# Node blocks of 224 in place of 192 in a graph-attention kernel, with crowded blocks' surplus edges done in two shared tiles

## The diff under test

A block has 224 nodes (112 partitions), which makes 447 blocks and 112 groups. The 128 edge slots of a block stay. For each block the kernel counts the slots that hold the same node as the last slot (`margin`). A block with more than 128 edges lists its edges past the slots together with the margin, so that every listed node has all its edges on the list. The listed edges of all blocks are numbered in one row; the first 256 go into two tiles of 128. After the last group GpSimd gathers their sources, destinations, features and rows; the two tiles go through transposes, products, softmax (an equality mask of destinations, 128 x 256 a tile) and layer norm, one step in each of the drain's steps, and one row a node is scattered to the output after all stores. Only blocks whose list passes 256 go to `repair`.

```diff
@@ -19,7 +19,7 @@
 P = 128
 N_NODES, N_EDGES, F, FE = 100000, 50000, 64, 32
 FV = F + FE
-NPB = 192
+NPB = 224
 PW = NPB // 2
 NW = -(-N_NODES // NPB)
...
 NWP = 5 * WC
 RE = 400
 RQ = N_EDGES // RE
+OT = 2
+NO_NODE = 2 * N_NODES
 BIG = 1.0e30
...
@@ -455,6 +529,14 @@
                     edge_features(q // 2 - 1)
                 if isinstance(q, int) and q == RING - 1:
                     sp.wait_ge(s_wef_out, 80)
+                if isinstance(q, int) and q == 3:
+                    sp.wait_ge(s_margin, 1)
+                    sp.dma_start(margin_scratch.rearrange("(c p) -> p c", c=5), margin[:],
+                                 allow_slow_non_contiguous=True).then_inc(s_margin_out, 16)
+                if isinstance(q, int) and q == 5:
+                    sp.wait_ge(s_margin_out, 16)
+                    sp.dma_start(margin_row[:], margin_scratch.unsqueeze(0).to_broadcast([P, NWP])
+                                 ).then_inc(s_margin_row, 16)
                 load(q + 1, (j + 1) % RING)
                 m = q - 13
@@ -522,6 +605,35 @@
                                             ).then_inc(s_gath[j], 16)
             quads(pool, step, NQ - 1)
 
+            pool.wait_ge(s_o_edge, 1)
+            for t in range(OT):
+                pool.indirect_dma_start(out=o_dst_i[:, t:t + 1], out_offset=None, in_=dst.unsqueeze(1),
+                                        in_offset=bass.IndirectOffsetOnAxis(ap=o_edge[:, t:t + 1], axis=0)
+                                        ).then_inc(s_o_dst, 16)
+                pool.indirect_dma_start(out=o_src[:, t:t + 1], out_offset=None, in_=src.unsqueeze(1),
+                                        in_offset=bass.IndirectOffsetOnAxis(ap=o_edge[:, t:t + 1], axis=0)
+                                        ).then_inc(s_o_src, 16)
+            for t in range(OT):
+                pool.indirect_dma_start(out=o_v[:, t, F:FV], out_offset=None, in_=ef,
+                                        in_offset=bass.IndirectOffsetOnAxis(ap=o_edge[:, t:t + 1], axis=0)
+                                        ).then_inc(s_o_ef, 16)
+            pool.wait_ge(s_o_dst, 16 * OT)
+            for t in range(OT):
+                pool.indirect_dma_start(out=o_x[:, t, :], out_offset=None, in_=x,
+                                        in_offset=bass.IndirectOffsetOnAxis(ap=o_dst_i[:, t:t + 1], axis=0)
+                                        ).then_inc(s_o_x, 16)
+            pool.wait_ge(s_o_src, 16 * OT)
+            for t in range(OT):
+                pool.indirect_dma_start(out=o_v[:, t, 0:F], out_offset=None, in_=x,
+                                        in_offset=bass.IndirectOffsetOnAxis(ap=o_src[:, t:t + 1], axis=0)
+                                        ).then_inc(s_o_vx, 16)
+            pool.wait_ge(s_o_out, 1)
+            all_stored(pool)
+            for t in range(OT):
+                pool.indirect_dma_start(out=out, out_offset=bass.IndirectOffsetOnAxis(ap=o_row_i[:, t:t + 1], axis=0),
+                                        in_=o_out[:, t, :], in_offset=None, bounds_check=N_NODES - 1,
+                                        oob_is_err=False).then_inc(s_o_store, 16)
+            pool.wait_ge(s_o_store, 16 * OT)
 
             def fix(g):
                 pool.wait_ge(s_where, g + 1)
@@ -593,6 +705,18 @@
                     act.wait_ge(s_soft, k * 6 + 3)
                     ge(act, s_col, k)
                     nc.scalar.activation(weight[:], shifted[:], ACT.Exp).then_inc(s_exp, 1)
+                if isinstance(q, int) and q == NQ + 4:
+                    act.wait_ge(s_o_tr, 1)
+                    nc.scalar.copy(o_vt[:].rearrange("p t e -> p (t e)"), o_vt_ps)
+                    nc.scalar.copy(o_xt[:].rearrange("p t e -> p (t e)"), o_xt_ps).then_inc(s_o_cp, 1)
+                if isinstance(q, int) and q == NQ + 7:
+                    act.wait_ge(s_o_max, 1)
+                    nc.scalar.activation(o_weight[:], o_drop[:], ACT.Exp).then_inc(s_o_exp, 1)
+                if isinstance(q, int) and q == NQ + 9:
+                    act.wait_ge(s_o_var, 1)
+                    nc.scalar.activation(o_ln[:], o_moments[:, :, 1], ACT.Ln, bias=eps_col[:]).then_inc(s_o_ln, 1)
+                    act.wait_ge(s_o_ln, 1)
+                    nc.scalar.activation(o_rstd[:], o_ln[:], ACT.Exp, scale=-0.5).then_inc(s_o_ln, 1)
             quads(act, step, NQ - 1 + 13)
 
@@ -685,7 +809,8 @@
                     ge(pe, s_cp, q)
                     for w in range(4):
                         nc.tensor.transpose(vt_ps[:, w, :], v_sb[:, j, w, :], ident[:])
-                    pe.wait_ge(s_x[j], i * 16 + 16)
+                    rows = NW - 4 * (NQ - 1) if isinstance(q, int) and q == NQ - 1 else 1
+                    pe.wait_ge(s_x[j], i * 16 + 16 * rows)
                     for w in range(4):
                         last = nc.tensor.transpose(xt_ps[:, w, :], x_sb[:, j, w, :], ident[0:PW, 0:PW])
                     last.then_inc(s_tr, 1)
@@ -704,8 +829,51 @@
                                                 y2[:, (j - 9) % 2, w, :, :].rearrange("p j f -> p (j f)"),
                                                 start=False, stop=(w == 3))
                     last.then_inc(s_h, 1)
+                if isinstance(q, int) and q == NQ + 3:
+                    pe.wait_ge(s_parts, 4 * NQ)
+                    pe.wait_ge(s_o_key, 1)
+                    for t in range(OT):
+                        last = nc.tensor.transpose(o_key_ps[:, t * P:(t + 1) * P], o_wide[:, t, :], ident[:])
+                    last.then_inc(s_o_key_row, 1)
+                if isinstance(q, int) and q == NQ + 4:
+                    pe.wait_ge(s_cp, NQ)
+                    pe.wait_ge(s_o_ef, 16 * OT)
+                    pe.wait_ge(s_o_vx, 16 * OT)
+                    pe.wait_ge(s_o_x, 16 * OT)
+                    for t in range(OT):
+                        nc.tensor.transpose(o_vt_ps[:, t * P:(t + 1) * P], o_v[:, t, :], ident[:])
+                    for t in range(OT):
+                        last = nc.tensor.transpose(o_xt_ps[:, t * P:(t + 1) * P], o_x[:, t, :], ident[:])
+                    last.then_inc(s_o_tr, 1)
+                if isinstance(q, int) and q == NQ + 5:
+                    pe.wait_ge(s_o_cp, 1)
+                    for t in range(OT):
+                        nc.tensor.matmul(o_prod_ps[:, t, 0:F], o_vt[:, t, :], edge_w[:, 0:F], start=True, stop=True)
+                        nc.tensor.matmul(o_prod_ps[:, t, F:F + 1], o_vt[:, t, :], edge_w[:, F:F + 1],
+                                         start=True, stop=False)
+                        nc.tensor.matmul(o_prod_ps[:, t, F:F + 1], o_xt[:, t, :], attn_dst[0:F, 0:1],
+                                         start=False, stop=True)
+                        nc.tensor.matmul(o_prod_ps[:, t, F + 1:2 * F + 1], o_xt[:, t, :], node_w[0:F, 0:F],
+                                         start=True, stop=False)
+                        last = nc.tensor.matmul(o_prod_ps[:, t, F + 1:2 * F + 1], ones3[:, 0:P], bias3[:, 0:F],
+                                                start=False, stop=True)
+                    last.then_inc(s_o_prod, 1)
+                if isinstance(q, int) and q == NQ + 6:
+                    pe.wait_ge(s_o_logit, 1)
+                    for t in range(OT):
+                        last = nc.tensor.transpose(o_logit_ps[:, t * P:(t + 1) * P], o_wide[:, t, :], ident[:])
+                    last.then_inc(s_o_logit_row, 1)
+                if isinstance(q, int) and q == NQ + 8:
+                    pe.wait_ge(s_ycp, NQ)
+                    pe.wait_ge(s_o_yw, 1)
+                    for t in range(OT):
+                        for u in range(OT):
+                            last = nc.tensor.matmul(o_z_ps[:, t, 0:F + 1], o_mask[:, u, t * P:(t + 1) * P],
+                                                    o_yw[:, u, :], start=(u == 0), stop=(u == OT - 1))
+                    last.then_inc(s_o_z, 1)
             quads(pe, step, NQ - 1 + 9)
 
+            pe.wait_ge(s_o_out, 1)
             pe.wait_ge(s_cp, NQ)
             pe.wait_ge(s_parts, 4 * NQ)
             pe.wait_ge(s_r, NQ)
@@ -842,10 +1011,14 @@
             done(nc.vector.scalar_tensor_tensor(parity[:, :, 1], pair_col[:], -2.0, local_col[:],
                                                 ALU.mult, ALU.add))
             nc.vector.tensor_scalar(parity[:, :, 0], parity[:, :, 1], -1.0, 1.0, ALU.mult, ALU.add)
+            done(nc.vector.tensor_tensor(like_last[:], local[:], local[:, :, P - 1:P].to_broadcast([WC, 5, P]),
+                                         ALU.is_equal))
+            nc.vector.tensor_reduce(margin[:], like_last[:], AX.X, ALU.add).then_inc(s_margin, 1)
             def chunk_table(n):
 
                 if n == 1:
                     dve.wait_ge(s_first_row, 16)
+                    dve.wait_ge(s_margin_row, 16)
                     nc.vector.memset(ones_row[:], 1.0)
                     nc.vector.tensor_copy(begin[:], first_row[:, 0:NW])
```

(191 more changed lines are left out.)

## The program it belongs to

```python
h_src, h_dst = x[src], x[dst]
e = h_src @ attn_w[0, :64] + h_dst @ attn_w[0, 64:] + attn_b[0]
e = where(e >= 0, e, 0.2 * e)
m = h_src @ proj_w[:, :64].T + edge_attr_32 @ proj_w[:, 64:].T
e_exp = exp(e - segment_max(e, dst)[dst])
alpha = e_exp / segment_sum(e_exp, dst)[dst]
z = segment_sum(alpha[:, None] * m, dst)
out = layernorm(x + relu(concatenate([x, z], 1) @ apply_w.T + apply_b))
```

## The kernel as it stood

| what | before |
|---|---|
| median of the timed runs | 879.68 us |
| the profiled execution: time / span | 876.77 us / 874.9 us |
| TensorE matmul (PE) busy | 704.2 us, 80% |
| VectorE (DVE) busy | 635.8 us, 73% |
| GpSimd (POOL) busy | 580.2 us, 66% |
| ScalarE (ACT) busy | 557.7 us, 64% |
| granted TensorE clock, mean | 0.896 |
| bytes moved by DMA | 111.04 MB, mean 127 GB/s |
| chain that ended last | POOL 56%, issue 21%, PE 9%, DVE 5%, DMA 5% |

### Its profile

One profiled execution on the slowest core, in us unless ns is written; L12 is line 12 of the kernel. 1 busy time (PEld: TensorE's weight loads), 2 busy tenths in 40 slices (PEclk: granted clock), 3 DMA queues, 4 the chain that ended last, 5 costly groups with the idle time before them and its releaser, 6 DMA issues.

```text
span 874.9 us, 22360 instructions
## 1 busy us (share of the span) xinstructions
PE 704.2 (80%) x6062; PEld 635.1 (73%) x6062; DVE 635.8 (73%) x3173; ACT 557.7 (64%) x1637; POOL 580.2 (66%) x561
## 2 busy tenths in 40 slices
PE   3155579998898999899899988999998998996311
PEld 2054468988898988898788888888888987985201
DVE  4334347878786987877787887887887888689745
ACT  0012113887686887787787877877876876787800
POOL 2576457777777777777777777777777777750010
PEclk9557559999998999999999999999999999899755
DMA  2798895656555655555555555555565665441200
GB/s 22 202 194 236 236 248 134 142 126 128 127 128 111 143 126 127 125 126 129 125 126 120 133 126 129 127 128 127 132 133 118 139 139 128 103 110 47 64 9 2
DMA packets 210251, 111.04 MB, mean 127 GB/s; under 512 B 87515, under 2 KB 200248, under 8 KB 209048
## 3 DMA queue, kind: packets, MB, share of 16 engines
q1 hardware_dynamic: 192056, 82.86, 38.4%
q0 software_dynamic: 18112, 27.35, 16.8%
HBM read 74.98 MB, written 35.16 MB: 126 GB/s over the span
## 4 chain that ended last, share of the span: by engine, by line
POOL 56%; issue 21%; PE 9%; DVE 5%; DMA 5%; ACT 2%; POOLq 1%; DVEq 0%; SPq 0%
POOL v_sb L519 55%; DMA v_sb<-in_x,src_now 2%; ACT out_sb L587 2%; PE bank L699 2%; PE bank L703 1%; PE bank L649 1%; DMA win_src_i<-in_src,start_i 1%; PE bank L687 1%; PE bank L654 1%; DVE stats L987 1%; PE bank L690 1%; POOL win_ef L494 1%; PE bank L696 0%; PE bank L629 0%; POOL win_src_i L500 0%
## 5 line engine op out<-in xcount | busy, mean ns | idle before, releaser
L519 POOL DMA_INDIRECT v_sb<-in_x,src_now x524 | 556.6, 1062 | 166.7 <-issue 157.3
L587 ACT ACTIVATE out_sb<-r_sb,shift,rstd 96x64 f32<-96x64 f32 x1048 | 360.1, 428 | 0.0
L699 PE MATMUL bank<-node_w,xt_sb 128*96 128x128 f32 x1048 | 218.7, 292 | 0.0
L703 PE MATMUL bank<-y,hot 128*96 128x128 f32 x1048 | 210.7, 284 | 7.5 <-DVE y L953 7.5
L566 ACT COPY vt_sb<-bank 96x512 f32<-96x512 f32 x131 | 76.2, 582 | 198.2 <-PE bank L690 196.0
L987 DVE BATCH_NORM_STATS2 stats<-r_sb 96x6 f32<-96x64 f32 x1048 | 171.4, 204 | 1.3
L699 PEld LDWEIGHTS bank<-node_w,xt_sb 128*96 128x96 f32 x1048 | 145.9, 170 | 30.7 <-issue 30.7
L703 PEld LDWEIGHTS bank<-y,hot 128*96 128x96 f32 x1048 | 150.4, 171 | 10.3 <-DVE y L953 10.3
L649 PE MATMUL bank<-edge_w,vt_sb 96*128 96x128 f32 x1048 | 148.1, 287 | 9.4 <-ACT xt_sb L568 9.4
L970 DVE SCALAR_TENSOR_TENSOR r_sb<-bank,x_sb 96x512 f32<-96x512 f32 x131 | 89.4, 682 | 80.2 <-ACT out_sb L587 65.1
L649 PEld LDWEIGHTS bank<-edge_w,vt_sb 96*128 96x128 f32 x1048 | 136.4, 203 | 11.6 <-ACT xt_sb L568 11.6
(11 more groups left out here) (228 smaller groups left out, 612.2 us busy)
## 6 DMA issues: line engine op xcount, KB each, us to landing
x_sb<-in_x SPq DMA_DIRECT2D x130, 192.0 KB, 3.5
out<-out_sb SPq DMA_DIRECT2D x130, 192.0 KB
pair_b<-pair_scratch SPq DMA_DIRECT2D x131, 96.0 KB
ef_scratch<-win_ef SPq DMA_DIRECT2D x5, 1792.0 KB, 8.3
v_sb<-in_x,src_now POOLq DMA_INDIRECT x524
v_sb<-ef_scratch SPq DMA_DIRECT2D x131, 64.0 KB, 3.4
first_row<-first_scratch SPq DMA_DIRECT2D x1, 280.0 KB, 3.7
dst_rows_i<-in_dst SPq DMA_DIRECT2D x1, 195.3 KB
```

The lines of the kernel that those rows point to most:

```text
L519: pool.indirect_dma_start(out=v_sb[:, j, w, 0:F], out_offset=None, in_=x, in_offset=bass.IndirectOffsetOnAxis(ap=src_now[:, j // 6, 4 * (j ...
L587: last = nc.scalar.activation(out_sb[:, slot, b, :], r_sb[:, (j - 13) % 4, b, :], ACT.Identity, bias=shift[:, (j - 13) % 4, b:b + 1], scal ...
L699: nc.tensor.matmul(h[0:PW, at:at + 2 * F], xt_sb[:, (j - 9) % RING, w, :], node_w[:], start=False, stop=False)
L703: last = nc.tensor.matmul(h[0:PW, at:at + 2 * F], hot[:, (j - 9) % 2, w, :], y2[:, (j - 9) % 2, w, :, :].rearrange("p j f -> p (j f)"), st ...
```

## Expected

GpSimd's gathers were taken to bound the middle, TensorE close behind. From 879.7 us, 90 for fewer groups, 29 at the end and 5 at the start were subtracted: 755.7 us, predicted as 756 us, range 738 to 778.

## Timing with the edit

Change in run time: -13.4%.

The changed kernel takes 762.78 us, the median of four runs (760.59 to 768.92), against 881.38 us (879.2 to 884.86) for the kernel before: a ratio of 0.8662, with a 95% interval of 0.8601 to 0.8724. The forecast was 756 us, with a range of 738 to 778. In a second set of runs two of the four executions of the changed kernel fell in a slower state, and its figure for that set is the mean of the other two, 762.4 us.

The account below looks back on a forecast made before the run.

Parts of the forecast that it names:

- the first step of the forecast: Middle of the kernel: GpSimd's four gathers take 5.43 us a group; 19 groups fewer at unchanged pace remove 103 us.
- The pace: Middle of the kernel: 5.55 us a group with two engines so close, 622 us against 711 us, 90 us less.
- TensorE would need about 5.2 us a group: Middle of the kernel: eight wider matmuls a group gain 16 ns each, raising TensorE from about 5.07 us.
- The start: First 160 us of the kernel: smaller edge windows may give 5 us.
- The end: After the groups: 50 us of repair becomes 21 us of added drain, scatter and end, 29 us less.
- The repair's removal: From 824.6 us to the end: two repair passes, about 50 us, vanish, with about 165 listed edges under 256 slots.
- The scatter and the end: Behind the drain: a scatter that waits for every store, and the end, 9 us.
- The drain: After the last group: ten gathers and a serial chain on an already busy VectorE add 12 us.
- The rival that was named: End: listed edges exceed 256, each block beyond costing about 45 us, three making 890 us; chance of slower 0.03.

## Afterwards

### Why the prediction was right in its time, and wrong in two of its terms

**The main cause of the gain** is that 76 gathers of source rows are gone (19 groups of four). A gather of 128 rows with its issue takes GpSimd 1.36 us before and 1.37 us after, so 76 of them are 103 us. That they set the pace was the first step of the forecast, and it held: with one gather more in each of the 112 groups the kernel took 892.9 us, about 130 us more. The Trainium skill, in "DMA: Bandwidth & Descriptors" (section "SWDGE vs HWDGE vs iDMA"), says that the descriptors of transfers issued by GpSimd are computed by software there. No run here shows that step by itself; it fits that the added gather of 8 bytes a row took 1,059 ns and one of 256 bytes a row 1,015 ns.

**The pace** was forecast to slow from 5.43 to 5.55 us a group, since TensorE gets more columns and is nearly as slow. It was 5.50 us (5.44 before by the same rows), but TensorE was not the reason: from 240 to 660 us GpSimd waited for it 1.2 us in all, and each gather itself took 13 ns longer (1,069 ns for 1,056). Why it did stays open. The forecast that TensorE would need about 5.2 us a group held: from 220 to 500 us it transposed 54 groups, 5.19 us each. That it is busy 272.75 of these 280 us is in part a late start that it makes up: it had transposed 24 groups by 220 us, where the kernel before had 28, and GpSimd gathered only 51 groups in this stretch.

That TensorE is close to being the limit was right too. When block-table work was packed two parts a step, the last transpose came 24 us behind the last gather, and the kernel took 781.5 us. When the table was spread thinly behind the edge windows, with the drain reordered, the last gather came 14 us earlier than with the drain reordered alone, but the last transpose only 2.7 us earlier.

**The start** was forecast to give 5 us through smaller edge windows, with no row behind the figure. It lost about 3 us: the 113th gather starts at 220.65 us, in the kernel before at 217.55 us. The bytes did shrink (1,536 KB a window for 1,792), but the new count of edges that share the last slot's node goes through device memory among the windows. With that moved behind them the fifth window was written at 126.3 us, with it among them at 133.9, and in the kernel before at 126.9. What this delay costs the kernel is not shown: with 224-node blocks, the old repair and no such count the fifth window was written at 126.7 us, and by 220 us as many gathers had started as in the changed kernel (112).

These terms together were forecast at 95 us (90 + 5), and the last gather starts 96.3 us earlier (680.3 for 776.6 us). A gain of about 99 us by the groups (103 less 4, since 335 gathers start 12 ns further apart) and a loss of 3 us at the start gave nearly the sum by other parts; that it agrees so well is luck.

**The end** is the term that was mis-sized: 29 us gained were forecast, about 11 us came. The repair's removal was right. With the two passes left out of the kernel before, it took 838.8 us, 42.5 us less; 45.5 us stood behind the last store, and the forecast had 50. The scatter and the end were forecast at 9 us and take 12.2. The drain was forecast to grow by 12 us, and grew by 21 (from 49.2 to 70.6 us between the last transpose and the last store). With the shared tiles' work left out it was 49.6 us and the kernel took 737 us, so the width of the blocks has no part in it.

The forecast put 12 us on the shared tiles' chain, as added work of a VectorE that is busy already, and added no price for the order of the engines. The traces divide the 21 us in three parts:

- About 10 us come from the order of the parts. TensorE's part of a step stood behind output matmuls that wait for VectorE, and VectorE waited for that part at the head of its next step. With the parts moved ahead of the other work on TensorE and ScalarE, and one search on VectorE moved to a later step, the drain took 60.6 us, and VectorE's waits for TensorE's part fell from 12.1 us to 0.4. The kernel took 757.0 us, 5 to 6 us less than the changed kernel's 762.4 and 762.8 us in two sets of runs; that the traces give more is not explained.
- About 3.5 us go with TensorE's clock. In the reordered drain the granted clock was 0.50 (1.2 GHz) from 710 to 720 us, after TensorE had been busy 1.02 us of the 2 us before. With spare matmuls the clock stayed at 1.00 (2.4 GHz) from 700 to 720 us and the drain took 57.1 us; in a kernel without them, whose clock was 1.00 and then 0.86 there, it took 57.2 us. The times don't show this part: 754.8 us with the spare matmuls, 757.0 without, with intervals that overlap. The Trainium skill, in "TensorE: Matmul & The Clock Gate" (Part 1, "The HAM clock gate"), says that the lower level is the default and activity releases it. The traces agree in part: with TensorE kept busy the clock did not fall, but once it had fallen it stayed at 0.50 through 10 us in which TensorE was busy all the time.
- The rest, 7.5 us, is not reduced by either; VectorE is busy 9.1 to 9.7 of 10 us there with the tiles and the held clock, and 9.4 to 9.7 without the tiles, so its added work seems to have no idle time to go to; this is argued, not tested.

The rival that was named, more listed edges than slots, did not come: the trace has no repair pass. With the old repair alone the same 224-node blocks took 2,295 us, in 60 passes of 26 us: thirty crowded blocks, at two passes each.

In the two profiles the sum is 96.3 + 11.2 = 107.5 us. The timed medians differ by 118.6 us, the profiled execution of the changed kernel being the longest of its four. The forecast of 756 us lay 7 us below the median, inside the range. By the traces its 124 us of gain are 16.5 us too many: 18 too many at the end and 8 at the start, and 9 too few by the groups. That the median comes closer is luck.

All the orderings that were tried, taken together, made 751.9 us (749.2 to 754.8), with no work removed. The changed kernel without the shared tiles' work, which leaves the listed nodes incomplete, took 737.0 us.

### What to carry to other kernels

Where an engine pays by the instruction, as GpSimd did here for a gather of 128 rows whatever its bytes, make its units fuller, and give the rare overflow a shared path of fixed size in place of a loop for each case. A chain that is put into a drain can cost more than its instructions: write down, step by step, which engine's part stands behind which wait, and put the chain's parts ahead of work that waits for the same engine. Work that is moved to a calmer stretch is best spread thinly there, or it can take the lead that another engine lives on.

### What the runs showed of the hardware that was not expected

- VectorE stands still for 3.3 us about once in each round of 12 groups, without a wait that the profile shows (13.3 us in four stops from 300 to 600 us). In the changed kernel TensorE waited for VectorE 2.8 us in all in that stretch; with the table's work packed two parts a step it waited 16.4 us, 4.1 us a round.
- Cutting the moving side of a matmul from 112 columns to 2 saved 31 ns of 262. The weight load of 128 x 112 beside it takes 181 ns, and the mean granted clock fell from 0.888 to 0.852.
- A transfer of 480 four-byte numbers (1.9 KB) took 9.1 to 12.3 us to land in the eight traces that have it among the large edge windows, and 9.5 to 15.6 us in the three that have it later. In the eight, with the broadcast of its result there too, the fifth window was written at 131.7 to 135.1 us; in the three, at 126.3 to 127.1 us.
- After the granted clock had fallen to 0.50 in the reordered drain, TensorE was busy all of the 10 us from 710 to 720 us and the clock stayed there; from 720 to 722 us it was 0.93.
